# Products that nobody reads, put into PE's score steps that have no pieces of the maxima beside them

## The chip, the cores and the metric

One Trainium2 chip, all 8 of its cores. Each core runs the same program on its own share of the work, and no core waits for another. The metric is the device time of the slowest core in microseconds. PE is the matrix engine (TensorE), ACT the scalar engine, DVE the vector engine, POOL is GpSimd, SP the engine that issues most transfers.

## The reference, cut to what matters

Four transformer layers, each an attention-like block and a feed-forward block, around a residual of 2 sequences by 1,024 tokens by 128 features. Layers 2 and 3 have softmax attentions, and the change lies in these two alone:

```python
# layer 2: causal, 16 heads of 8 features, alibi bias
scores = jnp.einsum('bhqd,bhkd->bhqk', q, k) * scale
scores = scores + alibi_bias(H, L)[None]
attn = jax.nn.softmax(scores, axis=-1)
ctx = jnp.einsum('bhqk,bhkd->bhqd', attn, v)
...
# layer 3: two maps per head, each of 8 features, values of 16
probs = jax.nn.softmax(attn1, axis=-1) - lam * jax.nn.softmax(attn2, axis=-1)
out = jnp.einsum('bhij,bhjd->bhid', probs, v)
```

## The kernel before

Queries and keys are stored as sums of bf16 parts, so that one bf16 product over 48 to 54 rows gives scores of fp32 accuracy. Both attentions (`A2`, causal, 1,024 queries; `A3`, 256 queries of the core's own quarter, two maps) run the same routine on PE, `attention_products` (L580), and its counterparts on ACT (`exponentials`, L1037), DVE (`maxima`, L1232) and POOL (`maxima_transfers`, L475).

The work of an attention is cut into 8 *sets* (four heads of one map, up to 512 queries). A set is cut into *blocks* of keys, and each block into two *steps*, one per pair of heads. `A2` has 96 steps, and its sets begin at 0, 8, 16, 24, 32, 48, 64 and 80; `A3` has 64, and its sets begin every 8. In step k PE does, in this order:

- `scores(k)` (L635, matmuls of L648, for diagonal blocks also the masks of L607) into one of three buffers of two PSUM banks each. It waits until the buffer's last reader is done, and at a set's first step also for the transfer of the set's maxima.
- the step's row work, as the plan (`plan_rows`, L161) lists it in `rows_beside[k]`: *pieces* (L611, matmuls of L623: scores of a later set laid out by query, of which DVE takes row maxima at L1241), *max* (`turn_max`, L630, the transpose of L633: the negated maxima of a later set are turned into PSUM bank 7, `TURN_BANK`), and *out* (`turn_out`, L672, matmuls of L678: the output of an ended set is turned into the same bank).
- `weighted(...)` (L655, matmuls of L666, fp32): the exponentials of three steps before times the values, into PSUM bank 6.

ACT takes the exponential of each step (L1063), copies turned maxima out of bank 7 after the exponential of the step they were turned in (L1052), and copies the output of a set out of bank 6 (L1045); the first weighted product of the next set waits for that copy. DVE reads turned outputs from bank 7 (L1261, L1265). POOL splits the turned maxima into three bf16 parts (L483 to L489) and issues six small transfers that put them beside the queries (L496, `qs<-mpart`); the first scores of their set wait for these.

The plan spreads the pieces over the steps by their cost and by the step where their maxima are due. They run out before the steps do: in `A2` no step from 73 on has a piece, nor have 25, 32, 41, 48, 57 and 64; in `A3` none from 50 on. The last set's maxima are turned at step 74 of `A2` and step 51 of `A3`, the outputs of ended sets four steps after each set's end (in `A2` 12, 20, 28, 36, 52, 68 and 84, in `A3` 12, 20 and so on to 60).

Of the kernel before, what the change touches and what calls it, by code (L numbers as in the profile page):

```python
# [21 lines left out]
P = 128  # L22
# [32 lines left out]
def places(items):  # L55
    at, out = 0, {}
    for name, width in items:
        out[name] = (at, width)
        at += width
    return out, at  # L60
# [12 lines left out]
DUOS = SLOTS // HALVES  # L73
# [3 lines left out]
AV_BANK, TURN_BANK = 6, 7  # L77
# [120 lines left out]
def adaln_stack(nc, x_in, wmod_in, w_in, columns_in, rows_in, expertb_in, ident_in, rope_in, rope_own_in, masks_in,  # L198
# [5 lines left out]
    with ExitStack() as ctx:  # L204
        def sb(name, shape, dt=F32):
            return ctx.enter_context(nc.sbuf_tensor(name, shape, dt))

        def sem(name):
            return ctx.enter_context(nc.semaphore(name))
# [12 lines left out]
        ident = sb("ident", [P, P])  # L222
        half16 = sb("half16", [P, 6, P], BF16)
        ident16, mask16 = half16[:, 0:2, :], half16[:, 2:6, :].rearrange("p (w o) t -> p w o t", w=2)
        ones = sb("ones", [P, P])
# [26 lines left out]
        ps = ctx.enter_context(nc.psum_tensor("ps", [P, 8, CH], F32))  # L252
# [22 lines left out]
        own_at, _ = places([("rope", 2 * OWNP), ("h", OWNP), ("q", 2 * OWNP), ("x", (OT + 1) * C), ("ctx", 2 * OWNP), ("block", OWNP)])  # L275
# [33 lines left out]
        def s(name):  # L309
            if name not in S:  # L310
                S[name] = sem(name)
            return S[name]
# [267 lines left out]
        def attention_products(pe, a, amid=()):  # L580
# [9 lines left out]
                pe.wait_ge(s(n + ("_mx" if kind == "piece" else "_exp")), k + 1)  # L590

            def turn_free(use):

                if use not in a.turn_before:
                    return
                kind, k = a.turn_before[use]
                if kind == "max":
                    pe.wait_ge(s("att_mcopy"), a.after("mcopy") + k + 1)
                else:
                    pe.wait_ge(s(n + "_oread"), k + 1)  # L600

            def both_masked(buffer, at, which):

                for other in range(2):
                    for half in range(HALVES):
                        rows = slice(HALF * half, HALF * (half + 1))
                        last = pe.matmul(ps[:, 2 * buffer + half, at:at + P], ident16[rows, other, :], mask16[rows, which, other, :],  # L607
                                         start=False, stop=other == 1)
                return last
# [20 lines left out]
            def turn_max(i):  # L630
                pe.wait_ge(s("att_neg"), a.after("neg") + i + 1)
                turn_free(("max", i))
                pe.transpose(ps[0:a.mrows, TURN_BANK, 0:P], negm[:, 0:a.mrows], ident[:]).then_inc(s("att_mturn"), 1)  # L633

            def scores(k):  # L635

                b, duo = divmod(k, DUOS)
                i, unit, qc, kt, f = a.blocks[b]
                if duo == 0 and b in a.starts:
                    pe.wait_ge(s(f"{n}_mld{i % 2}"), 16 * 6 * (i // 2 + 1))  # L640
                use = ("score", k)
                buffer_free(use)
                diag = a.causal and kt >= TPC * qc
                at = a.duo(unit, duo)
                for j in range(a.kpb):
                    for half in range(HALVES):
                        rows = slice(HALF * half, HALF * half + a.max_row + 3)
                        last = pe.matmul(ps[:, 2 * a.buffer[use] + half, j * a.qwidth + f:(j + 1) * a.qwidth],  # L648
                                         ks[rows, at, (kt + j) * P:(kt + j + 1) * P],
                                         q_stack(a, qc)[rows, at, f:a.qwidth], start=True, stop=not diag)  # L650
                if diag:
                    last = both_masked(a.buffer[use], f, 0)
                last.then_inc(s(n + "_sc"), 1)

            def weighted(b, half):  # L655

                i, unit, qc, kt, f = a.blocks[b]
                if half == 0:
                    pe.wait_ge(s(n + "_exp"), DUOS * (b + 1))
                    if b in a.starts and i:  # L660
                        pe.wait_ge(s(n + "_ocopy"), i)
                last = None
                for j, lo, hi in a.halves(b)[half]:
                    for sl in range(SLOTS):
                        row, k = STRIP * sl, DUOS * b + sl // HALVES
                        last = pe.matmul(ps[row:row + STRIP, AV_BANK, lo:hi], v[:, unit // a.maps, kt + j, sl],  # L666
                                         pslots[:, k % PSLOTS, sl % HALVES, j * a.qwidth + lo:j * a.qwidth + hi],
                                         start=(kt == 0 and half == 0), stop=(b in a.ends and j == a.kpb - 1), skip_group_check=True)
                if last and not any(a.halves(b)[half + 1:]):
                    last.then_inc(s(n + "_pv"), 1)  # L670

            def turn_out(j):  # L672

                pe.wait_ge(s(n + "_ocopy"), j + 1)
                turn_free(("out", j))
                at = 0 if a.causal else A2.out_cols
                for t in range(a.otiles):
                    last = pe.matmul(ps[:, TURN_BANK, t * a.out_cols:(t + 1) * a.out_cols],  # L678
                                     side(j % 2)[:, t * P:(t + 1) * P], heads[:, at:at + a.out_cols], start=True, stop=True)
                last.then_inc(s(n + "_oturn"), 1)  # L680
# [6 lines left out]
                row_work[kind](x)  # L687
            for part in amid:
                part()
            for k, items in enumerate(a.rows_beside):  # L690
                if k < a.nsteps:
                    scores(k)
                for kind, x in items:
                    row_work[kind](x)
                if a.weighted_at(k):
                    weighted(*a.weighted_at(k))

        @block.tensor
        def _(pe):
# [181 lines left out]
            value_products(pe, A2, lambda t: hF[:, t * P:(t + 1) * P], w(2, "v"), C)  # L881
            pe.wait_ge(s("ld_const"), 64)
            attention_products(pe, A2)
            pe.wait_ge(s("a2_oread"), len(A2.ends))
            for c in range(NCH):
# [91 lines left out]
            front_turn()  # L977
            pe.wait_ge(s("front_made"), 4)
            attention_products(pe, A3, [lambda t=t: front_values(t) for t in range(NT)] + [front_context])
            pe.wait_ge(s("a3_odone"), A3.groups)  # L980
            for hf in range(2):
# [863 lines left out]
```

## Time and profile before

| | us |
|---|---|
| median of 3 runs | 663.43 (659.47, 665.59, 663.43) |
| the profiled execution | 657.08 |
| its span on the slowest core (core 4) | 655.3 |
| spans of the eight cores | 644.2 to 655.3 |
| attention 2 on core 4, first scores to last | 224.1 to 359.8 |
| attention 3 on core 4, first scores to last | 532.8 to 633.5 |

Times in the profile count from the start of the span. Busy time of PE is that of matmuls with modelled ends, so that two neighbours may overlap by a little. The granted clock is the share of TensorE's full rate that the chip let through: 1.00 or 0.50 at any moment, and a mixture in a longer stretch.

### The profile page before, as it was taken

To read this page: it belongs to the slowest core of one execution; us is meant where nothing else is said; L and a number is where in the kernel's file an instruction comes from. 1 tells how busy PE (TensorE), PEld (TensorE's weight loads), DVE (VectorE), ACT (ScalarE), POOL (GpSimd) and SP (SyncE) were. 2 spreads that over 40 slices of the span, in tenths; PEclk is the share of its full clock that TensorE was granted. 3 is DMA by queue.
4 is the path that set the end of the run, shared out by engine and by line. 5 is a ranking of instruction groups with operands and counts; after the bars stand their busy time and mean duration, and the time that the engine had idled before them with its cause. 6 is when DMAs were issued, how large, how long until landed. Compare 5 with 4: busy or idle time off the path is not lost.

```text
span 655.3 us, 8720 instructions; the slowest of 8 cores (644.2 to 655.3 us)
## 1 busy us (share of the span) xinstructions
PE 477.7 (73%) x3380; PEld 224.3 (34%) x3380; DVE 387.2 (59%) x785; ACT 242.3 (37%) x362; POOL 107.7 (16%) x196
## 2 busy tenths in 40 slices
PE   2923756759662289898879699999746549989774
PEld 2411423347231144433323454444323212323222
DVE  4898464644553278877720455555595648989303
ACT  3510332220030045566666222222134016777652
POOL 1022111110100134220220100000031202524300
PEclk9956578768975579999987879999976557999777
DMA  8400003906038600000000625000017930000000
GB/s 218 112 1 0 1 0 59 277 2 107 26 114 179 93 2 5 3 1 3 2 3 1 199 54 180 0 1 0 17 39 235 159 49 2 3 1 2 3 2 8
DMA packets 26192, 35.39 MB, mean 54 GB/s; under 512 B 5134, under 2 KB 19158, under 8 KB 25870
## 3 DMA queue, kind: packets, MB, share of 16 engines
q1 hardware_dynamic: 23078, 34.67, 22.3%
q0 software_dynamic: 3072, 0.16, 0.3%
q8 instruction: 27, 0.44, 0.3%
q14 instruction: 15, 0.12, 0.1%
HBM read 27.39 MB, written 7.27 MB: 53 GB/s over the span
## 4 chain that ended last, share of the span: by engine, by line
PE 42%; DVE 21%; issue 10%; DMA 9%; POOL 8%; ACT 7%; SPq 2%; POOLq 0%; ACTq 0%; DVEq 0%
PE ps L666 6%; DVE mcol L1241 5%; PE ps L903 4%; PE ps L912 4%; PE ps L914 4%; PE ps L648 4%; DMA qs<-mpart 4%; POOL qs L496 4%; ACT work L1063 4%; PE ps L623 2%; DVE stats L1302 2%; DMA kd<-work 2%; DVE xn L1313 2%; DMA work<-gates 1%; PE ps L786 1%
## 5 line engine op out<-in xcount | busy, mean ns | idle before, releaser
L1241 DVE TENSOR_REDUCE mcol<-ps 128x2 f32<-128x1024 f32 (+3 forms) x160 | 163.5, 1061 | 63.5 <-PE ps L607 34.9
L1063 ACT ACTIVATE work<-ps 128x1024 f32<-128x1024 f32 (+3 forms) x160 | 142.0, 897 | 117.1 <-PE ps L648 65.9
L666 PE MATMUL ps<-work 128*32 128x256 f32 (+2 forms) x1216 | 96.9, 395 | 2.2 <-ACT xn L1045 1.7
L648 PE MATMUL ps<-qs,ks 51*128 51x256 bf16 (+2 forms) x448 | 63.3, 329 | 40.6 <-DMA qs<-mpart 32.4
L623 PE MATMUL ps<-ks,qs 48*128 48x512 bf16 (+4 forms) x320 | 63.0, 399 | 17.8 <-DVE mcol L1241 7.3
L1715 POOL TENSOR_TENSOR rstd<-var,mhalf 128x4 f32<-128x4 f32 (+1 forms) x21 | 21.7, 1034 | 277.7 <-DVE var L1308 231.3
L648 PEld LDWEIGHTS ps<-qs,ks 51*128 51x128 bf16 (+1 forms) x448 | 17.0, 96 | 103.8 <-issue 48.6
L496 POOL DMA_DIRECT2D qs<-mpart x96 | 49.7, 525 | 4.7 <-POOL mpart L489 4.7
L706 PE MATMUL ps<-ident,xn 128*128 128x128 f32 x72 | 19.8, 433 | 29.8 <-DVE xn L1313 29.0
L1581 DVE TENSOR_TENSOR work<-work,ps 128x512 f32<-128x512 f32 x32 | 21.9, 686 | 32.6 <-PE ps L914 29.4
L1185 ACT ACTIVATE work<-ps 128x512 f32<-128x512 f32 x32 | 18.9, 597 | 59.1 <-PE ps L912 59.0
L607 PE MATMUL ps<-half 64*128 64x128 bf16 x512 | 38.6, 237 | 0.0
L483 POOL CAST mpart<-mturned 16x128 bf16<-16x128 f32 (+1 forms) x16 | 4.5, 280 | 206.0 <-ACT mturned L1052 206.0
L666 PEld LDWEIGHTS ps<-work 128*32 128x32 f32 x1216 | 25.2, 112 | 35.6 <-issue 25.4
L1261 DVE RECIPROCAL rz<-ps 128x16 f32<-128x16 f32 (+1 forms) x16 | 3.7, 228 | 52.6 <-PE ps L678 52.4
L903 PE MATMUL ps<-work,w 128*128 128x512 f32 x64 | 33.1, 599 | 1.9 <-DVE work L1592 1.9
L912 PE MATMUL ps<-hT,w 128*128 128x512 f32 x64 | 34.3, 619 | 0.0
L914 PE MATMUL ps<-hT,w 128*128 128x512 f32 x64 | 33.6, 607 | 0.0
L623 PEld LDWEIGHTS ps<-ks,qs 51*128 51x128 bf16 (+1 forms) x320 | 16.7, 99 | 40.5 <-DVE mcol L1241 14.6
L607 PEld LDWEIGHTS ps<-half 64*128 64x128 bf16 x512 | 26.7, 105 | 8.9 <-issue 3.3
L1078 ACT ACTIVATE hT<-ps,mod 128x512 f32<-128x512 f32 x14 | 10.8, 778 | 45.5 <-PE ps L706 37.0
L1091 ACT ACTIVATE work<-ps,mod 128x512 f32<-128x512 f32 x8 | 5.5, 688 | 54.9 <-PE ps L868 28.3
(257 smaller groups left out, 642.9 us busy)
## 6 DMA issues: line engine op xcount, KB each, us to landing
work<-gates SPq DMA_DIRECT2D x22, 256.0 KB, 6.5
work<-in_vpad SPq DMA_DIRECT2D x2, 2048.0 KB, 14.8
w<-in_w SPq DMA_DIRECT2D x1, 3072.0 KB, 23.9
kd<-work SPq DMA_DIRECT2D x6, 384.0 KB, 3.1
ks<-kd SPq DMA_DIRECT2D x4, 576.0 KB, 15.2
kd<-work SPq DMA_DIRECT2D x6, 256.0 KB, 3.4
work<-in_wmod SPq DMA_DIRECT2D x1, 1152.0 KB
work<-in_rope SPq DMA_DIRECT2D x1, 1024.0 KB, 6.2
```

What stands on the lines that cost most here:

```text
L496: pool.dma_start(q_stack(a, qc)[r:r + 1, at:at + DUOS, :].rearrange("r n (q t) -> r (n q) t", t=P), mpart[rows, i % 2, p, :]).then_inc(s(f ...
L607: last = pe.matmul(ps[:, 2 * buffer + half, at:at + P], ident16[rows, other, :], mask16[rows, which, other, :], start=False, stop=other == 1)
L623: last = pe.matmul(ps[:, 2 * a.buffer[use] + half, 0:keys], q_stack(a, qt // a.otiles)[rows, at, qt % a.otiles * P:(qt % a.otiles + 1) * P ...
L648: last = pe.matmul(ps[:, 2 * a.buffer[use] + half, j * a.qwidth + f:(j + 1) * a.qwidth], ks[rows, at, (kt + j) * P:(kt + j + 1) * P], q_st ...
L666: last = pe.matmul(ps[row:row + STRIP, AV_BANK, lo:hi], v[:, unit // a.maps, kt + j, sl], pslots[:, k % PSLOTS, sl % HALVES, j * a.qwidth ...
L903: pe.matmul(ps[:, c % 2, :], w(2, "w3")[:, m * C:(m + 1) * C], arr(8)[:, (k % 2) * CH:(k % 2 + 1) * CH], start=(m == 0), stop=(m == 2 * E ...
L912: pe.matmul(ps[:, 4 + 2 * (m % 2), :], w(2, "w1")[:, m * P:(m + 1) * P], hF[:, tok(c)], start=True, stop=True).then_inc(s("h1_mm"), 1)
L914: pe.matmul(ps[:, 5 + 2 * (m % 2), :], w(2, "w2")[:, m * P:(m + 1) * P], hF[:, tok(c)], start=True, stop=True).then_inc(s("h2_mm"), 1)
L1063: act.activation(pslots[:, k % PSLOTS, :, f:CH], ps[:, buffer:buffer + 2, f:CH], ACT.Exp).then_inc(s(n + "_exp"), 1)
L1241: dve.tensor_reduce(columns[:, i % 2, :, duo, qt % a.otiles, pc], ps[:, buffer:buffer + 2, 0:keys], AX.X, ALU.max).then_inc(s(n + "_mx"), 1)
L1581: dve.tensor_tensor(product, arr(9)[:, (k % 2) * CH:(k % 2 + 1) * CH], ps[:, 5 + 2 * (m % 2), :], ALU.mult).then_inc(s("swiglu"), 1)
L1715: pool.tensor_tensor(rstd[:, tiles], var[:, tiles], mhalf[:, tiles], ALU.pow).then_inc(s("rstd"), 1)
```

## The change

Ahead of the scores of a step that has no pieces, PE also multiplies the identity matrix by a matrix of ones, fp32, 128x128 by 128x128, into bank 7. No engine reads the result. This happens only at steps at least two after the last use of bank 7, and it waits until that use has been read. At the first step of a set three such products are made, at others one. `turn_free` keeps its meaning; its body moves into `turn_read`, which the new function also calls.

```diff
             def turn_free(use):
-
-                if use not in a.turn_before:
-                    return
-                kind, k = a.turn_before[use]
+                if use in a.turn_before:
+                    turn_read(a.turn_before[use])
+
+            def turn_read(use):
+
+                kind, k = use
                 if kind == "max":
                     pe.wait_ge(s("att_mcopy"), a.after("mcopy") + k + 1)
                 else:
                     pe.wait_ge(s(n + "_oread"), k + 1)
+
+            def keep_busy(use, count):
+
+                turn_read(use)
+                for _ in range(count):
+                    pe.matmul(ps[:, TURN_BANK, 0:P], ident[:], ones[:], start=True, stop=True)
...
+            turned, at = ("max", 0), -1
             for k, items in enumerate(a.rows_beside):
+                if k < a.nsteps and k >= at + 2 and not any(kind == "piece" for kind, _ in items):
+                    keep_busy(turned, 3 if k // DUOS in a.starts and k % DUOS == 0 else 1)
+                for x in items:
+                    if x[0] != "piece":
+                        turned, at = x, k
                 if k < a.nsteps:
                     scores(k)
```

## Rows read from the trace of the kernel before

**Rows 1.** The page's head: span, PE's busy time, granted clock in 40 slices.

```profile
span 655.3 us, 8720 instructions; the slowest of 8 cores (644.2 to 655.3 us)
PE 477.7 (73%) x3380; PEld 224.3 (34%) x3380; DVE 387.2 (59%) x785; ACT 242.3 (37%) x362; POOL 107.7 (16%) x196
PEclk9956578768975579999987879999976557999777
```

**Rows 2.** The chain that ended last, attention 2, set 6: start, us, what.

```profile
311.90 0.26 ACT mturned L1052
...
316.70 2.52 DMA qs<-mpart
```

**Rows 3.** Timeline, attention 2, steps 79 to 88, PE: start, us, what, idle before.

```profile
337.00 0.43 PE L666 MATMUL ps<-work 128*32 128x128 f32 x8
...
339.87 0.61 PE L648 MATMUL ps<-qs,ks 54*128 54x512 bf16 x2 [2.44 <-DMA qs<-mpart]
...
344.48 1.08 PE L666 MATMUL ps<-work 128*32 128x256 f32 x8 [1.33 <-ACT xn L1045]
...
345.50 0.61 PE L648 MATMUL ps<-qs,ks 54*128 54x512 bf16 x2
...
346.04 1.92 PE L678 MATMUL ps<-heads,xn 128*128 128x36 f32 x8
...
353.50 0.39 PE L648 MATMUL ps<-qs,ks 54*128 54x512 bf16 x2
```

**Rows 4.** Busy time by stretch, core 4: stretch, us, engines, then granted clock.

```profile
278.40:281.60 3.20, 3.20 (x26) 1.03 (x22) 2.10 (x2) 2.25 (x4) 0.00 (x0) 0.50 0.00 0
339.80:353.30 13.50, 12.10 (x80) 3.98 (x80) 0.55 (x2) 8.14 (x9) 0.00 (x0) 0.50 0.00 0
353.50:360.10 6.60, 6.60 (x108) 2.72 (x104) 0.00 (x0) 5.39 (x8) 0.00 (x0) 1.00 0.01 2
623.10:629.80 6.70, 5.61 (x44) 1.37 (x48) 0.00 (x0) 3.71 (x5) 0.00 (x0) 0.50 0.00 0
```

**Rows 5.** Timeline, attention 3, steps 53 to 63: scores of PE, three exponentials of ACT.

```profile
618.33 0.39 PE L648 MATMUL ps<-qs,ks 51*128 51x256 bf16 x4
...
618.82 2.85 ACT L1063 ACTIVATE work<-ps 128x1024 f32<-128x1024 f32 x3 [0.65 <-PE ps L648]
...
619.22 0.39 PE L648 MATMUL ps<-qs,ks 51*128 51x256 bf16 x4
...
624.14 0.61 PE L648 MATMUL ps<-qs,ks 51*128 51x256 bf16 x4 [3.06 <-DMA qs<-mpart]
...
625.69 0.61 PE L648 MATMUL ps<-qs,ks 51*128 51x256 bf16 x4
...
633.48 0.39 PE L648 MATMUL ps<-qs,ks 51*128 51x256 bf16 x4
```

**Rows 6.** Timeline, full rate: fp32 matmuls of like form, and what follows them.

```profile
189.05 0.61 PE L578 MATMUL ps<-w,hT 128*128 128x128 f32 x4
...
332.57 0.28 PE L633 MATMUL ps<-ident,negm 128*16 128x128 f32 x1
332.78 0.64 PE L666 MATMUL ps<-work 128*32 128x256 f32 x8
...
630.53 0.66 PE L678 MATMUL ps<-heads,xn 128*128 128x68 f32 x4
...
631.12 0.64 PE L666 MATMUL ps<-work 128*32 128x256 f32 x8
```

**Rows 7.** Timeline, attention 2: scores of steps 32, 33, 48 and 64.

```profile
275.71 0.39 PE L648 MATMUL ps<-qs,ks 54*128 54x512 bf16 x2 [0.66 <-DMA qs<-mpart]
...
276.39 0.39 PE L648 MATMUL ps<-qs,ks 54*128 54x512 bf16 x2
...
297.72 0.39 PE L648 MATMUL ps<-qs,ks 54*128 54x512 bf16 x2 [0.65 <-DMA qs<-mpart]
...
319.26 0.39 PE L648 MATMUL ps<-qs,ks 54*128 54x512 bf16 x2 [1.06 <-DMA qs<-mpart]
```

## The prediction

> **What bounds the kernel now.** I read the page's head first. TensorE is busy for 73% of the span, and its granted clock is one of two levels, so a slice of the clock line below 9 or 10 is a mixture of full rate (2.4 GHz) and half rate (1.2 GHz) [rows 1]. In the two attentions the line is high in the middle and falls at their ends. The profiled execution took 657.08 us (span 655.3 and 1.8 around it); the median of the three timed runs, 663.43, is 6.35 above it. I sum on the profiled one and add the change to the median.
>
> The chain of waits shows what sets the pace of an attention [rows 2]: at each new set the maxima are turned on PE, copied by ACT (at 311.90), split and sent by POOL, and their DMA lands at 319.2; only then may PE make the first scores of the set. Between a landing and the next turn, PE's own queue is the chain. Whatever lengthens PE's work there lengthens the kernel; whatever PE does while it waits for the landing is free.
>
> The timeline of the end of attention 2 shows the wait and what follows [rows 3]. PE's last work of set 6 starts at 337.00, and the scores of step 80 start at 339.87 after 2.44 us of idle time. At step 83 PE is idle for another 1.33 us, until ACT has copied the old output. The clock fell meanwhile: it is 0.50 from 339.8 to 353.3 and 1.00 from 353.5 on [rows 4]. Attention 3 has the same at step 56: 3.06 us idle, then 0.50 for 6.7 us [rows 4, 5]. A score step without pieces takes 0.89 us at full rate (618.33 to 619.22) and 1.55 at half (624.14 to 625.69) [rows 5]. At full rate PE is no longer behind ACT: three exponentials take 2.85, or 0.92 from start to start [rows 5].
>
> **What the change adds.** I walked through the plan of the steps. Attention 2 gets products at 27 steps, 35 products in all: three at 32, 48, 64 and 80, one at 25, 41, 57, 73, 74, 76 to 79, 81 to 84 and 86 to 95. Attention 3 gets 13: three at 56, one at 50, 51, 54, 55, 57 to 60, 62 and 63. Nothing is removed. A product is fp32, 128x128 by 128x128, so it runs as two instructions, as the fp32 products of L578 do (four for two products). The diff asks for a finished read of the turning bank; at all these steps the read is at least two steps old, so this wait I cost at nothing. (If it were open, scores and all behind them would wait for ACT's copy or DVE's read.)
>
> **Price of one product at full rate.** Low end: L578 makes four in 0.61, and a lone one of this width lasts 0.28, so they start 0.11 apart, weight loads hidden: 0.22 for two. High end: four instructions of L678, put between scores and weighted products, take 0.59 (630.53 to 631.12), 0.15 more than 4 x 0.11; with 128 columns in place of 68 in the last, 0.22 + 0.15 + 0.05 = 0.42. Nearest is the turn of the maxima, one instruction of the same 128 moving columns at the same place: 332.57 to 332.78, 0.21, so 0.10 on top of its 0.11 [rows 6]. I take 0.22 + 0.10 = 0.32, three in a row 0.76, and twice that at half rate, as 0.89 to 1.55 nearly is.
>
> The Trainium skill, "TensorE: Matmul & The Clock Gate", section on packing small matmuls, says that a weight load overlaps running matmuls only when it goes to another row group. Both loads would then stand open, and its figure for a load of 128 columns (columns over 1.2 GHz, 0.107 us) would give about 0.43 a product, and some 3 us more in the sum below. The L578 row shows loads hidden behind matmuls of the same rows, 0.11 apart [rows 6], so I don't go by it.
>
> **The sum, on the profiled core.**
> - Ahead of a turn, on the chain: steps 41, 57, 73 and 74, 4 x 0.32 = +1.3. Step 25 is free, because PE then waits for DVE's maxima anyway. The triples at 32 and 48 (0.76 each) stand before waits of about 0.66 [rows 7]: +0.1 each. The one at 64 is covered by 1.06 [rows 7]. Together +1.5.
> - The clock falls once after step 32 on this core. Set 4 takes 22.0 (275.71 to 297.72), set 5 21.5 (to 319.26) [rows 7]. The triple fills that wait: -0.5.
> - Steps 76 to 79 and the triple at 80: 4 x 0.32 + 0.76 = 2.0, within the 2.44 idle [rows 3]. Free. Without that cover it would be +2.0.
> - Steps 80 to 88 take 13.63 now (339.87 to 353.50) [rows 3]. I expect the clock to stay up, because PE now hardly pauses before 80. Up to step 84 there were 5.63, 0.7 of it work at half rate that shrinks; what is left, 4.9, is the chain through three exponentials and the copy, which hides the products of 81 to 83 (with 0.68 a step at full rate [rows 7] plus 0.32 they keep up with ACT). With 84's own product 5.2. Then four steps of 0.89, the turn of the output (8 instructions, 1.92 at half rate, about 1.0 at full) and three products: 3.6 + 1.0 + 1.0. Total 10.7, so -2.9.
> - Steps 89 to 95 ran at full rate anyway, bound by PE: 7 x 0.32 = +2.2.
> - Attention 3, steps 50 and 51, at half rate on this core and ahead of the last turn: 2 x 0.64 = +1.3.
> - Steps 54, 55 and the triple at 56: 1.4, within 3.06 idle [rows 5]. Free. But 1.6 us of idle time stay, more than the 1.33 of step 83. I expect the clock to fall here still, on the core that ends last among eight if not on all.
> - Then 57 to 59 carry products at half rate and 60, 62, 63 at full: 3 x 0.64 + 3 x 0.32 = +2.9.
>
> Sum: 1.5 - 0.5 - 2.9 + 2.2 + 1.3 + 2.9 = +4.5. The profiled execution would take 661.6, the median 667.9. A stall that is shortened by nothing moves nothing later: after each attention PE works through LayerNorms with gaps of its own, and no other core is waited for.
>
> **Rivals.**
> 1. The clock stays up after step 56 too. 624.14 to 633.48 is 9.34 now [rows 5]; at full rate 7 steps of 0.89, the output's turn of 0.59 and six products of 0.32 make 8.8, so -0.6 in place of +2.9: sum +1.0, 664.4. For it: the idle time falls from 3.06 to 1.6, near the 1.33 and 1.06 of other places. Against it: from 278.4 to 281.6 the clock was 0.50 on this core after a wait of only 0.66 [rows 4, 7].
> 2. It ends faster. One mechanism: the clock stays up everywhere, and a product costs its 0.22 (all loads hidden). Then +0.9 ahead of turns, -0.5, steps 80 to 88 in 4.9 - 0.3 + 0.2 + 4.6 + 0.7 = 10.1 (-3.5), +1.5, +0.9 at 50 and 51, and 8.2 for the end of attention 3 (-1.2): about -1.9, 661.5. It turns faster than now when a product costs under some 0.28. For it speaks L578's row, against it both other rows of the group. The Trainium skill, same page, section "HAM oscillation", has this as its advice: waits between bursts let the clock drop, and a burst then starts slow. That the drop follows waits the trace shows too [rows 3, 4].
> 3. The clock falls in attention 2 as well. The 1.33 us at step 83 stay, and PE's steps 80 to 83 are short ones with pauses between. Then steps 80 to 88 stay at 13.6 and carry four products of 0.64: +2.6 in place of -2.9. Sum +10.0, 673.4. Every core now falls there, but all come to it out of the long wait at 80, which goes.
> 4. The products do nothing for the clock and are all hidden: excluded, since PE is busy without a gap in steps 88 to 95 (6.60 of 6.60 us) [rows 4].
>
> **How the numbers follow.** Chances: the forecast 0.42, rival 1 0.22, rival 2 0.12, rival 3 0.24. About 1% is what a measurement of this kernel can tell from no change: 656.8 and 670.1 are the bounds. Rival 3 lies beyond the upper one in eight of ten cases (0.19), the forecast in one or two of ten, if the product costs 0.42 (28 units of a product are on the path, +2.8) (0.06): slower 0.25. Below the lower bound lies only a part of rival 2, where more is won back than I can count: 0.05. The same: 0.70. The range runs from a little under rival 2 to rival 3: 660.5 to 673.5.
>
> **What would show it.** After the change, the granted clock from step 80 to the end of attention 2 should be 1.00, with steps 81 to 95 at about 1.2 us from start to start in place of 0.89; if it is 0.50 there, rival 3 holds. The stretch from step 56 to 60 tells rival 1 from the forecast. Two instructions of one product should start 0.11 apart, and the next scores 0.32 later than they would; at 0.22 rival 2 gains, at 0.42 the sum is too low by 2.8. The wait before step 80 should shrink from 2.44 to about 0.4, with the landing no later after its turn than now. Wrong altogether would be the prediction if the chain between turn and landing, ACT's copy above all, moved by more than PE did.

## The result and the profile after

The changed kernel takes 666.45 us (median of 20 runs) where the kernel before takes 660.61 beside it (also 20), a ratio of 1.0081 with a 95% interval of 1.0051 to 1.0111: about 0.8% slower, within the 1% that was named as what can hardly be told from no change, though with 20 runs on each side the interval lies clear of 1. Some executions of either kernel show one die at a lower clock and take up to about 4% longer; the ratios leave those out. The profiled execution took 666.53 us. The page's head of the kernel after, to be read beside [rows 1]:

```profile
span 664.7 us, 8912 instructions; the slowest of 8 cores (652.4 to 664.7 us)
PE 501.8 (75%) x3476; PEld 243.0 (37%) x3476; DVE 387.9 (58%) x785; ACT 242.7 (37%) x362; POOL 107.7 (16%) x196
PEclk9956578657765568899996859999975666999996
q8 instruction: 27, 0.44, 0.3%
```

PE has 96 matmuls more, two for each of the 48 products, and as many weight loads, and no other instruction is new. Busy time reads 24 us more and the span 9, but the two pages show different cores (4 before, 2 after), and core 2 had stretches at a lower clock that are not the change's (last section). So what the change costs is read from stretches, below. In the kernel after the product stands in line 608, the scores in 656, the weighted products in 674, the turned output in 686, and ACT's copy of the old output in 1059.

The timeline of PE on core 4, steps 80 to 90 of attention 2, answers to [rows 3]:

```profile
346.53 0.94 PE L608 MATMUL ps<-ones,ident 128*128 128x128 f32 x6
347.39 0.39 PE L656 MATMUL ps<-qs,ks 54*128 54x512 bf16 x2
...
350.33 0.39 PE L656 MATMUL ps<-qs,ks 54*128 54x512 bf16 x2
351.74 0.64 PE L674 MATMUL ps<-work 128*32 128x256 f32 x8 [1.02 <-ACT xn L1059]
...
353.05 1.08 PE L686 MATMUL ps<-heads,xn 128*128 128x36 f32 x8
...
354.63 0.39 PE L656 MATMUL ps<-qs,ks 54*128 54x512 bf16 x2
354.95 0.64 PE L674 MATMUL ps<-work 128*32 128x256 f32 x8
355.52 0.49 PE L608 MATMUL ps<-ones,ident 128*128 128x128 f32 x2
355.94 0.39 PE L656 MATMUL ps<-qs,ks 54*128 54x512 bf16 x2
...
357.25 0.39 PE L656 MATMUL ps<-qs,ks 54*128 54x512 bf16 x2
```

The wait before step 80 is gone: three products start at 346.53 and the scores follow 0.86 later with no idle time named. The durations are those of full rate (0.39, 0.64; the turned output 1.08 in place of 1.92). What is left of the pauses is the one at step 83 (scores at 350.33), 1.02 us until ACT's copy is done. And the price of a product can be read off: 355.52 to 355.94 is 0.42, and a step takes 1.31 from scores to scores (354.63, 355.94, 357.25) where it took 0.89.

Attention 3 on the same core, around step 56 (its scores are the third row below), answers to [rows 5]:

```profile
624.92 0.49 PE L608 MATMUL ps<-ones,ident 128*128 128x128 f32 x2
...
627.54 0.93 PE L608 MATMUL ps<-ones,ident 128*128 128x128 f32 x6
628.91 0.39 PE L656 MATMUL ps<-qs,ks 51*128 51x256 bf16 x4 [0.43 <-DMA qs<-mpart]
629.80 0.49 PE L608 MATMUL ps<-ones,ident 128*128 128x128 f32 x2
630.22 0.39 PE L656 MATMUL ps<-qs,ks 51*128 51x256 bf16 x4
```

Of the 3.06 us of idle time, 0.43 is left, and the steps behind it run at full rate too. The granted clock, the number behind the busy time (core 4, answering to [rows 4]; the first row is a stretch ahead of every product):

```profile
246.00:270.00 24.00, 23.52 (x322) 0.81 0.02 3
340.00:352.00 12.00, 10.98 (x137) 1.00 0.02 2
352.00:362.00 10.00, 10.00 (x106) 1.00 0.01 2
600.00:614.00 14.00, 12.58 (x146) 1.00 0.02 3
617.00:632.00 15.00, 14.25 (x155) 1.00 0.01 2
```

The ends of both attentions are at 1.00 now. On core 2, the slowest of the span, the clock fell after all, behind the pause at step 83. Its clock, then its timeline:

```profile
352.00:362.00 10.00, 10.00 (x63) 0.59 0.01 2
```

```profile
351.92 0.64 PE L674 MATMUL ps<-work 128*32 128x256 f32 x8 [1.02 <-ACT xn L1059]
...
357.16 0.80 PE L608 MATMUL ps<-ones,ident 128*128 128x128 f32 x2
357.89 0.61 PE L656 MATMUL ps<-qs,ks 54*128 54x512 bf16 x2
...
360.17 0.61 PE L656 MATMUL ps<-qs,ks 54*128 54x512 bf16 x2
```

A step takes 2.28 us there (357.89 to 360.17) and a product 0.73. The seven other cores kept their clock behind the same pause, and all eight did in a second profiled execution; before, all eight lost it.

Worked out from the traces, the time from the scores of one step to those of another, median of the eight cores. "Change" is the second profiled execution of the changed kernel (run e8 below), since the first has a disturbed stretch ahead of step 32, of which the last section speaks; from step 32 on the two agree to 0.03 us in every column but the long one (76.15 in the first).

```
               A2                                                      A3
steps        24-32  32-48  48-64  64-80  80-84  84-88  88-95    0-48  48-56  56-60  60-63
before       11.01  21.29  21.24  20.61   5.00   7.49   6.34   77.19  12.84   5.36   3.27
change       11.70  21.73  21.70  21.47   5.33   5.83   9.27   76.35  12.03   5.55   4.11
```

The change gives +0.7, +0.4, +0.5, +0.9 and +0.3 up to step 84, -1.7 to step 88, +2.9 to step 95, and in attention 3 -0.8, -0.8, +0.2 and +0.8: +3.4 in all. By the ratios of two measurements, the change costs 0.81% and 0.62% of about 660, 5.3 and 4.1 us.

### The profile page after: what moved, and what is told of

The parts are those of the page before. It is cut to its first block, busy times and chain, and to the rows that moved or that the text cites. A ratio compares the mean times of both kernels' runs of the same rounds, so it can differ in the third digit from the quotient of the medians.

```text
span 664.7 us, 8912 instructions; the slowest of 8 cores (652.4 to 664.7 us)
## 1 busy us (share of the span) xinstructions
PE 501.8 (75%) x3476; PEld 243.0 (37%) x3476; DVE 387.9 (58%) x785; ACT 242.7 (37%) x362; POOL 107.7 (16%) x196
## 4 chain that ended last, share of the span: by engine, by line
PE 51%; DVE 20%; issue 9%; DMA 6%; ACT 6%; POOL 6%; SPq 2%; POOLq 0%; ACTq 0%; DVEq 0%
PE ps L674 7%; DVE mcol L1255 5%; PE ps L656 4%; PE ps L926 4%; PE ps L917 4%; PE ps L928 4%; PE ps L631 3%; ACT work L1077 3%; DMA qs<-mpart 3%; PE ps L876 3%; POOL qs L496 3%; PE ps L608 2%; DVE stats L1316 2%; PE ps L615 2%; DVE xn L1327 2%
## 5 line engine op out<-in xcount | busy, mean ns | idle before, releaser
L674 PE MATMUL ps<-work 128*32 128x256 f32 (+2 forms) x1216 | 95.2, 389 | 2.1 <-ACT xn L1059 1.8
L656 PE MATMUL ps<-qs,ks 51*128 51x256 bf16 (+2 forms) x448 | 61.2, 318 | 28.3 <-DMA qs<-mpart 23.4
L615 PE MATMUL ps<-half 64*128 64x128 bf16 x512 | 40.0, 245 | 0.0
```

## The experiments

**First group: which products help, and what one costs.** Four kernels, timed beside 658.14 for the kernel before.

*e1_in_waits* keeps only what stands in or beside the waits at steps 80, 83 and 56, 15 products:

```diff
-                if k < a.nsteps and k >= at + 2 and not any(kind == "piece" for kind, _ in items):
-                    keep_busy(turned, 3 if k // DUOS in a.starts and k % DUOS == 0 else 1)
+                extra = ({76: 1, 77: 1, 78: 1, 79: 1, 80: 3, 81: 1, 82: 1, 83: 1} if a.causal
+                         else {54: 1, 55: 1, 56: 3})
+                if k in extra:
+                    keep_busy(turned, extra[k])
```

> Products only where PE is idle anyway: one each before the scores of steps 76 to 79 and 81 to 83 and three before 80 in attention 2; one each at 54 and 55 and three at 56 in attention 3 (15 in place of 48). Theory (the loss of the change is the PE time of products outside the waits, 0.42 us each; the gain is the clock that stays at 1.00): steps 80 to 88 take about 9.5 us (12.5 before, 11.2 with the whole change), steps 88 to 95 stay at 6.3, steps 56 to 63 take about 7.1 (8.6 before, 9.7 with the change); in all about 4.5 us faster than before, ratio near 0.993. Rival (the products outside the waits are what keeps the clock up): the clock falls again after step 80 or after step 56, steps 80 to 88 take 12 us or more, and the time is that of before, ratio 1.000 or a little above.

Measured: 653.83 us, ratio 0.9931 (0.9906 to 0.9955). The kernel got faster. Steps 80 to 88 took 4.91 + 4.58 in place of 5.00 + 7.49, steps 88 to 95 the old 6.34, and 56 to 60 took 4.34 in place of 5.36. Seven of eight cores kept their clock after step 80 and all after step 56. Not all of the 0.7% is the products': the second group shows what else moved.

*e2_triples* keeps only the products at the first step of a set:

```diff
-                    keep_busy(turned, 3 if k // DUOS in a.starts and k % DUOS == 0 else 1)
+                    if k // DUOS in a.starts and k % DUOS == 0:
+                        keep_busy(turned, 3)
```

> Only the triples at the first step of a set stay (32, 48, 64, 80 in attention 2, 56 in attention 3). Theory (idle time in the wait decides on the clock): at step 80 idle time falls from 2.4 to about 1.5 us and the clock stays up in most cores until the second pause at step 83, where it may fall; at step 56 about 2.1 us stay idle and the clock falls in most cores, as before. Steps 80 to 88 between 9.5 and 12.5 us, steps 56 to 63 near 8.6; ratio 0.995 to 1.002. Rival (only the number of products near the wait matters, not what is idle): the clock stays up at both places and the ratio is that of the kernel with products in the waits alone.

Measured: ratio 0.9964 (0.9937 to 0.9992). The granted clock on core 4, end of attention 2 and then of attention 3:

```profile
342.00:352.00 10.00, 7.98 (x57) 0.58 0.00 0
618.00:632.00 14.00, 10.86 (x134) 1.00 0.01 2
```

In attention 2 the clock fell on all eight cores; steps 84 to 88 took 8.06. The triple leaves 1.6 us of idle time before step 80. On six cores the clock fell 0.4 to 1.2 us after the scores of step 80 began, ahead of the pause at step 83, on the other two (4 and 7) 2.8 and 3.3 us after, in that pause. So the triple at step 80 doesn't hold the clock alone. The singles that e1 has and e2 has not stand at 76 to 79 and at 81 to 83; no run has only one of these two groups. In attention 3 it stayed up on all eight cores, although PE idles before 56:

```profile
617.88 0.94 PE L608 MATMUL ps<-ones,ident 128*128 128x128 f32 x6
620.10 0.39 PE L656 MATMUL ps<-qs,ks 51*128 51x256 bf16 x4 [1.28 <-DMA qs<-mpart]
620.99 0.39 PE L656 MATMUL ps<-qs,ks 51*128 51x256 bf16 x4
```

That was not expected, and it breaks the prediction's way of judging a stall by its length alone: 1.28 us behind a triple kept the clock here, 1.02 us among the short steps 80 to 83 lost it on core 2 above. Nor is it told by the work around a stall alone: the same 1.02 us behind the same work kept the clock on the seven other cores. What decides between them was not settled.

*e3_doubled* makes two products wherever the change makes one (`else 2` in place of `else 1`).

> Two products in place of one at each single step, triples as in the change. It measures the price: steps 88 to 95 hold 7 singles and take 9.27 us with the change, 6.34 before, so one costs 0.42. If a product costs 0.22 of its own and 0.20 for breaking into PE's row of matmuls, the second adds 0.22 each: 10.8 us. If each costs 0.42 whole: 12.2 us. In all, some 20 more products on the path: +4.5 us over the change by the first theory (ratio to before about 1.015), +8.5 by the second (1.021).

Measured: 676.58 us, ratio 1.0262 (1.0206 to 1.0318). The timeline of core 4 late in attention 2:

```profile
355.90 0.71 PE L608 MATMUL ps<-ones,ident 128*128 128x128 f32 x4
356.54 0.28 PE L656 MATMUL ps<-qs,ks 54*128 54x256 bf16 x2
```

Two products take 0.64 (355.90 to 356.54), and steps 88 to 95 took 10.83 after 9.27 with one and 6.34 with none. So the second costs (10.83 - 9.27) / 7 = 0.22, exactly four starts 0.11 apart as in L578's row [rows 6], and the first (9.27 - 6.34) / 7 = 0.42: 0.22 for itself and 0.20 once, for breaking into PE's row of other shapes. The whole, though, was 1% more than expected, and the price doesn't explain that. Most of it lies in attention 3: steps 0 to 48 took 79.78 in place of 76.35 and 55 to 60 took 9.75 in place of 7.82. The second group bears on why.

*e4_outside* makes only the products that e1 leaves out (33):

```diff
-                if k < a.nsteps and k >= at + 2 and not any(kind == "piece" for kind, _ in items):
+                inside = range(76, 84) if a.causal else (54, 55, 56)
+                if k < a.nsteps and k >= at + 2 and k not in inside and not any(kind == "piece" for kind, _ in items):
```

> The complement of the products in the waits: those of the change at steps 76 to 83 of attention 2 and 54 to 56 of attention 3 are left out, the other 33 stay. Theory: the waits before steps 80 and 56 are as long as before, the clock falls to 0.50 after both, and products at half rate cost about 0.84: steps 80 to 88 take about 15 us (12.5 before, 11.2 with the change), steps 88 to 95 stay at 9.3, steps 56 to 63 near 12; 9 to 11 us slower than before, ratio near 1.015. Rival (products at each step keep the clock up, wherever they are): steps 80 to 88 stay at 11.2 and the ratio is that of the change, 1.008.

Measured: 674.06 us, ratio 1.0252 (1.0205 to 1.0298). The direction was right, the size was not: the half rate lasted longer than expected, so that steps 88 to 95 took 10.31 in place of 9.3 and steps 56 to 63 14.95 in place of 12. Core 4:

```profile
353.37 0.80 PE L608 MATMUL ps<-ones,ident 128*128 128x128 f32 x2
354.10 0.61 PE L656 MATMUL ps<-qs,ks 54*128 54x512 bf16 x2
...
356.38 0.61 PE L656 MATMUL ps<-qs,ks 54*128 54x512 bf16 x2
```

Without the products in the waits the clock falls after step 80 on all cores and after step 56 on five of eight, and each product then costs 0.73 (353.37 to 354.10) of a step of 2.28 (354.10 to 356.38). Steps 84 to 95 took 20.6 us against 13.8 before. The two halves of the change belong together: those in the waits lower the price of the others, and the others still cost more than they bring.

**Second group: why attention 3 got shorter ahead of any clock.** In the changed kernel the last two sets of attention 3 began earlier than the products explain. In each of them the time from POOL's first issue of the maxima to the scores was 0.7 to 0.8 us shorter. The trace has one more traffic that the change moves, transfers of program code: queue q8, kind "instruction", 27 packets and 0.44 MB on the page above, 16 KB each, which come in step with PE's instruction count. In attention 3 one comes every 12 us or so, nearly the 11.5 of a set, so it keeps its place in the set for several sets. To move it without touching the attention's steps, e5 puts 70 very small products (140 PE instructions) ahead of attention 3's scores in the kernel *before*, and e6 puts 58 in the kernel *after*:

```diff
+            if not a.causal:
+                for _ in range(70):
+                    pe.matmul(ps[0:32, TURN_BANK, 256:264], ident16[:, 0, 0:32], ident16[:, 0, 0:8], start=True, stop=True)
```

> The kernel before, with 70 tiny bf16 products (8 moving columns, 140 PE instructions) in PE's queue ahead of the first score step of attention 3, where PE waits for the first transfer of maxima. It puts PE's instructions of attention 3 at the same places as the change does (its 35 products of attention 2 are 140 instructions), with no product near a wait. Seen so far: a transfer of queue q8 (27 in the whole run, 16 KB each, one per 256 PE instructions) that lies between 1.6 and 3.8 us after a set's first maxima transfer goes with a set start that comes about 5.0 us after it in place of 4.2, and the change moved these transfers. Theory (place of PE's code transfers): the step before set 7 of attention 3 takes 3.1 us in place of 3.9, the one before set 6 2.2 in place of 2.8, steps 0 to 48 of attention 3 about 76.3 in place of 77.2, and the time falls by 1 to 1.5 us: ratio 0.998, not counting up to 2 us that the tiny products may cost. Rival (the waits in attention 3 are shorter because PE's clock or its products make the turn of the maxima earlier): these steps take what they took before.

> The whole change, with 58 tiny products (116 PE instructions) at the same place, so that 140 + 116 = 256 instructions stand ahead of attention 3's scores and q8's transfers fall where they fell before the change. Theory (place of code transfers): the waits ahead of sets 6 and 7 of attention 3 grow by 0.6 to 0.9 us each over the change's (step 47 from 2.2 to 2.8, step 55 from 2.3 to about 3.1), and the time is 1 to 2 us over the change's, ratio to before about 1.010. Rival: both steps stay at 2.2 and 2.3.

> The change itself once more, beside the others on one chip. In its first profile six of eight cores had a granted clock of 0.81 in the pieces' stretch of attention 2, where the kernel before had 1.00, and steps 0 to 32 took 3 us longer there than on the other two cores. If the change brings this about, it shows again, and the ratio is 1.008; if it belongs to that execution, it is gone in most cores, steps 0 to 32 take 51.8 us, and the ratio is 1.006 to 1.008, since the timed runs held both kinds.

Measured, beside 659.31: e5 0.9960 (0.9942 to 0.9978), e6 1.0097 (1.0064 to 1.0129), e8, which is the change itself once more, 1.0062 (1.0036 to 1.0088). The timeline of core 5, POOL's six issues for the last set of the kernel before and the scores that wait for them:

```profile
614.67 3.09 POOL L496 DMA_DIRECT2D qs<-mpart  x6 [0.29 <-POOL mpart L489]
...
619.69 0.39 PE L648 MATMUL ps<-qs,ks 51*128 51x256 bf16 x4 [2.96 <-DMA qs<-mpart]
```

and its DMA queues in that stretch, 614 to 621 us:

```profile
q0 software_dynamic: 192, 0.01, 1.5%
q8 instruction: 1, 0.02, 1.0%
...
qs<-mpart POOLq DMA_DIRECT2D x6, 1.0 KB, 1.9
```

5.02 us from issue to scores, with one instruction packet among the small ones. The kernel after, core 5, the same set:

```profile
612.30 3.09 POOL L496 DMA_DIRECT2D qs<-mpart  x6 [0.29 <-POOL mpart L489]
616.49 0.11 PEld L656 LDWEIGHTS ps<-qs,ks 51*128 51x128 bf16 x4 [1.54 <-DMA qs<-mpart]
```

4.19 us to the scores' weight load. In e5 and e6, core 5, the same set (e5) and the set before it (e6):

```profile
611.41 3.09 POOL L496 DMA_DIRECT2D qs<-mpart  x6 [0.29 <-POOL mpart L489]
615.60 0.11 PEld L648 LDWEIGHTS ps<-qs,ks 51*128 51x128 bf16 x4 [2.61 <-DMA qs<-mpart]
```

```profile
609.70 3.09 POOL L496 DMA_DIRECT2D qs<-mpart  x6 [0.29 <-POOL mpart L489]
614.55 0.12 PEld L656 LDWEIGHTS ps<-qs,ks 51*128 51x128 bf16 x4 [2.12 <-DMA qs<-mpart]
```

4.19 and 4.85. Over all eight cores, worked out from the traces (median time from first issue to scores; where the q8 packet starts after that issue):

```
              sets that begin at 48         sets that begin at 56
              to scores   q8 packet         to scores   q8 packet
before          4.90      +1.9 to +2.3        5.04      +2.0 to +2.6
after           4.17      before or none      4.20      before or none
e5 (before)     4.16      before or none      4.19      before or none
e6 (change)     4.81      +1.9 to +2.4        4.85      +1.6 to +2.1
e8 (change)     4.17      before or none      4.20      before or none
e3 (doubled)    5.03      +2.3 to +2.8        5.77      +3.4 to +3.9
e1 (in waits)   4.16      before              4.19      +0.4 to +0.5
e2, e7, e9      4.17      before              4.20      before
```

Where a packet of PE's instructions starts 1.6 us or more behind the small transfers' first issue, the scores come 0.6 to 0.9 us later, 1.6 in e3's last set; at +0.4 to +0.5 they don't. Attention 2 has the same: in e1 the packet starts 1.6 to 2.2 us behind the issue for step 80, which takes 4.70 us to the scores where e7 has it at +0.3 to +1.0 and takes 4.23. It is worth 0.4% of the whole in the kernel before: e5, where it is moved away, gives 0.9960. Put back into the change it gives 1.0097 in place of 1.0062 (for that pair the two intervals overlap; the packets and the waits do not). With the longer wait the clock also falls: ahead of steps 48 to 52 it fell on four of eight cores of the kernel before and on none of e5 (steps 48 to 55 8.36 on all eight cores there, up to 10.46 before). The change therefore was about 0.4% cheaper than its products, by an accident of where the 140 instructions of attention 2's products moved the packets. e3's packets stand late in three sets (also in the one that begins at 40, 4.98 us to the scores in place of 4.34), and the clock fell on all eight cores near step 48; that fits its extra 1%, but no run moved e3's packets to show it.

The last two rows matter for the first group. e1 and e2 had the packets out of the way too, and the kernel that they are compared with had not. Steps 48 to 56 took 11.46 us in e1, 11.47 in e2 and 11.46 in e5, which has no product there at all, after 12.84 before. So e2's 0.9964 is no more than what e5 has without any product, and of e1's 0.7% about 0.4% is the packets' and 0.3% the products'. The intervals of e1 and e5 overlap a little, but the 3.0 us that e1 saves in steps 80 to 88 (9.49 after 12.49) come behind the landing and are not the packets'.

**Third group: the part that pays.** *e7_fitted* has e1's products of attention 2, two at 32 and 48, three at 64, and of attention 3 the triple at 56 alone. *e9_fitted_83* adds three in the pause at step 83, between scores and weighted products:

```diff
+                extra = ({32: 2, 48: 2, 64: 3, 76: 1, 77: 1, 78: 1, 79: 1, 80: 3, 81: 1, 82: 1, 83: 1} if a.causal
+                         else {56: 3})
...
+                if a.causal and k == 83:
+                    keep_busy(turned, 3)
```

> Products only as far as a wait covers them: two ahead of steps 32 and 48, three ahead of 64, one each at 76 to 79 and 81 to 83 and three at 80 of attention 2; in attention 3 only the three at step 56. Against the kernel with products in the waits alone: the pairs at 32 and 48 should keep the clock from falling after these sets' starts, which it did there in 2 of 8 cores and costs 0.5 to 1.0 us on such a core; a pair takes 0.42 + 0.22 = 0.64, what the wait holds. Step 54 and 55 without products keep the clock too, as the triple alone did. Theory: ratio 0.992, spans of the eight cores within 6 us of each other. Rival (the pairs lengthen the chain ahead of the sets by their whole price): steps 32 to 64 take 43 us in place of 42.2, ratio 0.995.

> The kernel with fitted products, and three more at step 83 of attention 2, behind its scores and ahead of its weighted products, where PE waits for ACT's copy of the old output. There the clock still fell on three of eight cores (347 to 354 us), and their steps 84 to 88 took 6.0 to 7.1 us in place of 4.58. Theory (the second pause drops the clock, and three products of 0.85 us together fit into it): no core falls between 340 and 360 us, steps 84 to 88 take 4.6 on all eight, steps 80 to 84 at most 0.1 us more; ratio 0.990. Rival (the fall on these cores comes from the pause before step 80, by where it lies in time): two or three cores fall again, ratio 0.991.

Measured: e7 0.9911 (0.9888 to 0.9935), e9 0.9904 (0.9877 to 0.9931; 654.39 us beside 659.81). Both are faster than the kernel before and than the change; between e1, e7 and e9 the intervals overlap. Their intervals lie below e5's too (0.9960, from 0.9942), so some 0.5% to 0.6% is the products'; by stretches it is 3.0 us in steps 80 to 88 (9.49 after 12.49) and 0.8 in steps 56 to 60 (4.34 after 5.14 in e5). What the runs were to tell apart is the clock at step 84. In e7 three cores still lost it there, here core 5:

```profile
342.00:352.00 10.00, 8.98 (x75) 0.78 0.00 0
```

In e9 none of the eight did, here core 0, whose pause at 83 is filled:

```profile
340.00:352.00 12.00, 11.85 (x134) 1.00 0.02 2
352.00:360.00 8.00, 8.00 (x130) 1.00 0.01 2
```

```profile
346.91 0.94 PE L608 MATMUL ps<-ones,ident 128*128 128x128 f32 x6
348.00 0.64 PE L674 MATMUL ps<-work 128*32 128x256 f32 x8 [0.15 <-ACT xn L1063]
348.57 0.39 PE L656 MATMUL ps<-qs,ks 54*128 54x512 bf16 x2
```

Steps 84 to 88 took 4.58 on all eight cores of e9, and 4.58 on five and 6.00 to 7.13 on three of e7. That fits the pause at 83 as the cause of the second fall, but doesn't show it: with the pause open the clock fell on three of eight cores in e7, on one in e1 and in the first profile of the change, and on none in its second (e8) nor in e6. With so few falls, one profile without any can be luck.

## Why the prediction was right or wrong

The forecast was 667.9 and +4.5 us; measured were 666.45 and +5.3 (0.81%; e8: +4.1). The number is near, but by several misses that cancel. In one table, us, with "change" from e8:

```
                              forecast   core 4           medians of 8 cores
                              (core 4)   before change    before change
A2 24-64, turns and triples     +0.3     54.79  55.10     53.54  55.13
A2 64-80                        +0.6     20.61  21.48     20.61  21.47
A2 80-88, the clock stays up    -2.9     13.64  11.16     12.49  11.16
A2 88-95                        +2.2      6.34   9.27      6.34   9.27
A3 48-56                        +1.3     14.48  12.03     12.84  12.03
A3 56-63                        +2.9      9.34   9.66      8.63   9.66
sum                             +4.5            -0.5              +4.3
```

(Steps 0 to 48 of attention 3, for which nothing was forecast, are not in it: -0.8 by the medians.)

- **Right: the clock in attention 2.** It was 1.00 on core 4 from step 80 to the end, on seven of eight cores in one execution and on eight in the other. That PE's short pauses after 80 would not drop it was the forecast against rival 3, and e2, where it fell on all cores, and e1, where it stayed up on seven, show together that the products at 76 to 79 and 81 to 83 are what did it, though not which of them.
- **Right: the cover at step 80.** Steps 64 to 80 grew by 0.87 us, two products of 0.42 at 73 and 74; the ones at 76 to 79 and the triple cost nothing.
- **Failed: the price of a product.** The step that took 0.32, between a low end of 0.22 and a high end of 0.42, by the turn of the maxima as the nearest row. It measured 0.42, the high end, and with it the +2.8 us that the text put beside it. The row of one lone instruction gave the surcharge of 0.10; a pair pays 0.20, nearer to the 0.15 of L678's row [rows 6]. The nearest in shape was not the nearest in kind. The Trainium skill, "TensorE: Matmul & The Clock Gate", section on packing small matmuls, whose rule the text weighed and didn't go by, would have given an estimate of 0.43, close to the number measured; its reason (each load stands open) doesn't fit the second product of a step, which costs 0.22 in e3.
- **Failed: step 25 is free.** Steps 24 to 25 grew from 1.13 to 1.54 us on the median core: PE's wait for DVE's maxima in the steps after it did not take the 0.4 back: steps 24 to 32 took 11.70 with that product and 11.38 in e2 without it. The triple at 32, forecast at +0.1, cost 0.4 by the medians (11.38 after 11.01). These are small terms.
- **Failed: the clock falls after step 56.** This was a large miss, and rival 1 had the clock right, with a chance of 0.22. The forecast read the stall's length (1.6 us left) against 1.33 and 0.66 elsewhere. In the changed kernel only 0.43 was left, as the five products took 1.7 in place of 1.4 and the landing came 0.8 earlier, and the clock stayed up on all cores; in e2 it stayed up even with 1.28 left. Steps 56 to 63 cost +0.3 on core 4 and +1.0 on the median, in place of +2.9. Rival 1's sum missed as well (+1.0 in all): it had the same price and the same steps 48 to 56.
- **Failed: steps 48 to 56 cost +1.3.** "The landing no later after its turn than now" was said of step 80; that in attention 3 it would come *earlier*, 0.7 to 0.8 us a set, was in no step and no rival. Together with the clock, which no longer fell at step 48, this turned +1.3 into -2.5 on core 4 and -0.8 on the median, the largest miss of all.
- **Failed in method: one core as the base.** The sum was made on the slowest core. That one had falls of the clock, after step 32 of attention 2 and step 48 of attention 3, that half of the cores or more didn't have, and after step 80 it had a longer one, so its "before" was 1.1 to 1.6 us longer than the median in each of three stretches. Against it the change comes out at -0.5, against the medians at +4.3, and the measured +4.1 to +5.3 lies with the medians. Against the medians, what was forecast too cheap (the products, and steps 80 to 88, -1.3 in place of -2.9) cancels against what was forecast too dear (the waits and the clock of attention 3). That the sum came near is luck.
- **The rivals.** Rival 2 (faster at 0.22 a product) fell with the price. Rival 3 fell with the clock, yet e4, where the clock falls in attention 2 on every core, was 2.5% slower, more than rival 3's 1.5%. Behind rival 2 stood the Trainium skill, "TensorE: Matmul & The Clock Gate", section "HAM oscillation": a wait between bursts lets the clock drop, and the next burst starts slow. The traces of e1 and e9 agree, where the burst behind the filled wait before step 80 starts at 1.00 (steps 80 to 84 in 4.91 on every core).

## What to carry to other kernels

In this kernel unread work paid only in the waits that end just ahead of a PE-bound stretch: the kernels with 15 to 23 products in waits were 0.7% to 1.0% faster, of which 0.3% to 0.6% is the products' and the rest the moved packets', and the 33 products outside the waits cost more than they brought. Price such an instruction by a row with the same number of instructions at the same change of shape, and count each break into PE's row once. And judge a small change by stretches and medians over the cores, since PE's own code transfers, moved here by 140 instructions, and falls of the clock that only some cores have, are worth as much as the change. A run such as e5, the kernel before with only the code transfers moved, tells how much of a gain is theirs.

## What the runs showed of the hardware that was not expected

- **PE's code transfers delay small landings.** 27 packets of 16 KB for 3,380 matmuls and as many loads, some 250 instructions each. Where one started 1.6 to 2.8 us behind the first issue of six 1 KB transfers, the scores came 0.6 to 0.9 us later (4.8 to 5.0 in place of 4.2), 3.4 to 3.9 behind it 1.6 later (5.77, e3). That they are PE's follows from e5 and e6, where nothing but PE instructions moved them. Why a 16 KB packet holds up landings of 1 KB was not settled; an 8 KB packet of another instruction queue (q14), 2.1 us behind the issue for the set at step 16 of attention 3, held up nothing (4.17 in the kernel before).
- **A third level of the granted clock, 0.81.** In the first profiled execution of the changed kernel cores 0 to 5 had it from 239 to 282 us, ahead of or among the first products (the row above for core 4), while cores 6 and 7 had 1.00:

```profile
246.00:270.00 24.00, 22.66 (x352) 1.00 0.02 3
```

  It made steps 24 to 32 1.2 us longer (12.92 in place of 11.70) and the 24 steps before it about 2. It was not there in e8, the same kernel, nor in the kernel before, but cores 0 and 1 of e3 had it late and cores 2 and 3 early, so it comes and goes by the execution and is not put down to the change. The Trainium skill, "TensorE: Matmul & The Clock Gate", Part 1, names 13/16 of the clock as a limit on the current of a die whose cores do dense matmuls together; 0.81 agrees with that fraction. The section has the limit take a whole die; here two cores of the second die stayed at 1.00, and in e3 two cores at a time had it.
- **A stall's length alone doesn't tell whether the clock falls.** 1.28 us kept it (e2, step 56, eight cores of eight); 1.02 us at step 83 lost it on one core of eight in one execution of the change and on none in the other.
